# Regrouping a cross attention of 16 heads: query weights folded into the keys, output weights into the values, softmax weights in ten slabs of 128

## The edit

The query weights are turned once, so that per batch G = Wq_h K_h' is made for every head (`key_maps`) and the scores are n1 times G, in 3 wide matmuls per block where there were 8. The last feature of n1 is replaced by ones and its weights by bq; the other rows have the last row subtracted, since the features of n1 sum to zero. Per batch the values are folded with Wo (`value_maps`, 16 matmuls), copied out and packed by DMAs from 16 pieces of 77 rows into 10 slabs of 128. The softmax weights of a block, 1232 columns padded to 1280, are turned in 10 transposes, kept for the whole batch, and `project_out` multiplies them in 10 matmuls of 512 columns. Wo is centred once, so that the output needs no centring matmul. The key copies move from ScalarE (16 small ones) to VectorE (4).

```diff
-                def queries(b):
-                    pe.wait_ge(n_out, b * NORMS + 2)
-                    for a in range(XP):
-                        if a >= 3:
-                            pe.wait_ge(q2_ok, b * XP + a - 2)
-                        pe.matmul(bank[4 + a % 3][:, :], Wq_sb[:, a, :], n1, start=True, stop=True).then_inc(q2_mm, 1)
-
-                def context_values(b):
-                    pe.wait_ge(cb_ok, b + 1)
-                    pe.wait_ge(cen_out, b * CEN + 1)
-                    for j in range(2):
-                        last = pe.matmul((bank[2], bank[7])[j][0:S, :], cb, Wv_sb[:, j * 512:(j + 1) * 512],
-                                         start=True, stop=True)
-                    last.then_inc(vb_mm, 1)
+                def values(b):
+                    for a in range(XP):
+                        last = pe.matmul(bank[6 + a // 4][:, (a % 4) * S:(a % 4 + 1) * S], Wv_sb[:, a * P:(a + 1) * P],
+                                         ctxT[:, b], start=True, stop=True)
+                    last.then_inc(vt_mm, 1)
+
+                def key_maps(b):
+                    pe.wait_ge(kb_ok, b * 4 + 4)
+                    pe.wait_ge(wqt_ok, 2)
+                    pe.wait_ge(once_v, 4)
+                    for j, (a0, na) in enumerate(NP3):
+                        for a in range(na):
+                            last = pe.matmul(bank[(4, 5, 0)[j]][:, a * 2 * S:(a + 1) * 2 * S], WqT[:, a0 + a, :],
+                                             KB[:, a0 + a].rearrange("p x s -> p (x s)"), start=True, stop=True)
+                        last.then_inc(g_mm, 1)
+
+                def value_maps(b, half):
+                    pe.wait_ge(vt_ok, b * 2 + 2)
...
+                    for a in range(4 * half, 4 * half + 4):
+                        for par, rows in enumerate(head_rows):
+                            last = pe.matmul(bank[((6, 7), (1, 2))[half][par]][0:S, (a % 4) * D:(a % 4 + 1) * D],
+                                             VT[rows, a, :], Wo_sb[rows, a, :], start=True, stop=True)
+                    last.then_inc(vo_mm, 1)
 
                 def scores(b, n):
                     if b or n:
                         pe.wait_ge(sub_done, (b * NTB + n) * 3)
+                    if n == 0:
+                        pe.wait_ge(g_ok, b * 3 + 3)
+                        pe.wait_ge(vo_ok, b * 4 + 2)
+                        pe.wait_ge(n1x_ok, b + 1)
                     for j, (a0, na) in enumerate(NP3):
-                        for a in range(na):
-                            last = pe.matmul(bank[4 + j][:, a * 2 * S:(a + 1) * 2 * S],
-                                             Q2[:, a0 + a, n * P:(n + 1) * P],
-                                             KB[:, a0 + a].rearrange("p x s -> p (x s)"), start=True, stop=True)
-                        last.then_inc(sc_mm, 1)
+                        pe.matmul(bank[4 + j][:, 0:2 * na * S], n1x[:, n * P:(n + 1) * P],
+                                  G[:, 2 * a0 * S:2 * (a0 + na) * S], start=True, stop=True).then_inc(sc_mm, 1)
+
+                def turn_weights(b, n):
                     i = b * NTB + n
                     pe.wait_ge(pr_ok, i + 1)
...
+                    for q in range(3):
...
+                        for c in range(4 * q, min(4 * q + 4, NCH)):
+                            last = pe.transpose(bank[TURN_BANK[q]][:, (c % 4) * P:(c % 4 + 1) * P],
+                                                PR_all[:, n % 2, c * P:(c + 1) * P], ident[:, :])
                         last.then_inc(turn_mm, 1)
 
-                def weigh(b, n):
...
-                    for h in range(XH):
-                        a, par = h // 2, h % 2
-                        last = pe.matmul((bank[2], bank[7])[a // 4][DK * par:DK * par + DK, (a % 4) * P:(a % 4 + 1) * P],
-                                         VB[:, h * DK:(h + 1) * DK], PT[:, h, :], start=True, stop=True)
-                    last.then_inc(weigh_mm, 1)
-
                 def project_out(b):
-                    pe.wait_ge(xo_done, (b + 1) * (2 * NTB - 1))
-                    pe.wait_ge(xo_late, b + 1)
-                    for a in range(XP):
-                        last = pe.matmul(bank[0][:, :], Wo_sb[:, a, :], XO[:, a, :], start=a == 0, stop=a == XP - 1)
+                    pe.wait_ge(turned_a, 2 * NTB * (b + 1))
+                    pe.wait_ge(turned_v, NTB * (b + 1))
+                    pe.wait_ge(vo_in, 16 * NPIECE * (b + 1))
+                    for c in range(NCH):
+                        last = pe.matmul(bank[2][:, :], VO[:, c, :], PT(b, c), start=c == 0, stop=c == NCH - 1)
                     last.then_inc(wo_mm, 1)
...
+                def pack_values(b):
+                    sp.wait_ge(tail_set, 6)
+                    sp.wait_ge(wo_mm, b)
+                    for h in range(XH):
+                        sp.wait_ge(vo_ok, b * 4 + 2 * (h // 8) + 2)
+                        for s0, c, p0, n in pieces(h):
+                            sp.dma_start(VO[p0:p0 + n, c, :], VOs[s0:s0 + n, h, :]).then_inc(vo_in, 16)
...
-                        pe.wait_ge(wo_ok, b)
-                        pe.wait_ge(signs, 7)
-                        centre(ao)
...
                         centre(x1)
                         keys(b)
                         mean_square(b, 1)
-                        context_values(b)
+                        values(b)
                         spread_root(b, 1)
-                        queries(b)
...
+                        key_maps(b)
+                        value_maps(b, 0)
+                        value_maps(b, 1)
                         scores(b, 0)
...
                     for n in range(NTB):
                         if now:
-                            turn_weights(b, n, 0)
+                            turn_weights(b, n)
                             if n + 2 < NTB:
                                 scores(b, n + 2)
-                            turn_weights(b, n, 1)
...
+                def keep_keys(b, j):
...
+                    for par, rows in enumerate(head_rows):
+                        ve.tensor_tensor(KB[rows, 4 * j:4 * j + 4, par, :],
+                                         bank[j][rows, 0:4 * S].rearrange("p (a s) -> p a s", s=S),
+                                         vec[rows, at:at + 4].unsqueeze(2).broadcast_to([DK, 4, S]), ALU.add).then_inc(kb_ok, 1)
```

More of the change, by code:

```diff
@@ L1475, in decoder_kernel @@
         NTB = T // P
-        Q2 = late_region([XP, T])
-        XO = Q2
+        HS = XH * S
+        NCH = -(-HS // P)
+        PADDED = NCH * P
+        WqT = late_region([XP, P])
+        VOs = late_region([XH, D])[0:S]
+        PTx = wv_sb[:, :, :, :].rearrange("p a b n -> p (a b n)").rearrange("p (c t) -> p c t", t=T)
         ctxT = region([B, S])
-        cb = region([S])
         KB = region([XP, 2, S])
-        VB = region([XH * DK])[0:S]
-        PR = region([2, XH, S])
-        PT = region([XH, P])[0:S]
+        G = region([XH * S])
+        VT = mask[:, :, :].rearrange("p l t -> p (l t)")[:, 0:XP * S].rearrange("p (a s) -> p a s", s=S)
+        VO = region([NCH, D])
+        PR_all = region([2, PADDED])
         FH = hT[:, :].rearrange("p (f t) -> p f t", f=FT)
@@ L1486, in decoder_kernel @@
         sq, cen, gate, y1, n0, x1, n1 = [region([T]) for _ in range(7)]
+        n1x = late_region([T])
         y_t = region([T])
         sga, sgb, x2, n3 = [late_region([T]) for _ in range(4)]
-        ao, n2 = sgb, sga
+        n2 = sga
         u1_gate, u1_act = FH[0:R, 0], FH[0:R, 1]
@@ L1495, in decoder_kernel @@
         centre_w = region([P])
+        less_last = late_region([P])
+        bias_c = region([1])
+        wo_sum = region([2, XP])
         stat = region([2, NTB])
@@ L1506, in H2, with PR, PT, PT4 @@
             return kT[:, :, row(b)]
+        def PR(n):
+            return PR_all[:, n % 2, 0:HS].rearrange("p (h s) -> p h s", s=S)
+        def PT(b, c):
+            if c >= 2 * HP:
+                return PTx[:, c - 2 * HP]
+            return (qT, kT)[c // HP][:, c % HP, row(b)]
+        def PT4(b, q, n):
+            blk = slice(b * T + n * P, b * T + n * P + P)
+            return (qT[:, :, blk], kT[:, :, blk], PTx[:, :, n * P:(n + 1) * P])[q]
+        def pieces(h):
+            at, left = h * S, S
+            while left:
+                n = min(left, P - at % P)
+                yield S - left, at // P, at % P, n
+                at, left = at + n, left - n
+        NPIECE = sum(len(list(pieces(h))) for h in range(XH))
+        TURN_BANK = (0, 1, 7)
         tw = sem("tail_w")
@@ L1528, in decoder_kernel @@
         NORMS = 4
-        CEN = 3
+        CEN = 2
         TW_FF, TW_Q, TW_K, TW_V, TW_O, TW_SIGN = (16 * n for n in (3, 4, 5, 6, 7, 10))
@@ L1557, in _ @@
                         sp.dma_start(x_nat, x_v[b + 1]).then_inc(x_in, 16)
+                    pack_values(b)
                     if b:
@@ L1564, in _ @@
             def _(gp):
-                gp.memset(KB, 0.0).then_inc(kb_zero, 1)
```

(187 more changed lines are left out.)

39 lines of the change are left out of this document (11 added, 28 removed).

## The program it belongs to

```
# per batch b (4 of them), 512 tokens, width 128, 16 heads of 64, S = 77 context tokens
n1 = layernorm(x1)                       # no gain, no bias
Q  = n1 @ Wq + bq                        # 512 x 1024
K  = ctx[b] @ Wk + bk                    # 77 x 1024
V  = ctx[b] @ Wv + bv                    # 77 x 1024
A  = softmax(Q_h @ K_h.T / 8)            # per head h: 512 x 77
y  = concat_h(A_h @ V_h) @ Wo + bo + n1  # 512 x 128
x2 = layernorm(y) * ln_gamma + ln_beta + x1
```

## The kernel as it stood

| what | value |
|---|---|
| device time, median of 3 runs | 1158.13 us (1151.12 to 1161.43) |
| span of the profiled execution | 1164.9 us |
| TensorE busy, whole span | 1033.8 us, 89% |
| VectorE / ScalarE / GpSimd busy | 60% / 46% / 18% |
| from 847 to 895 us (softmax part of batch 1): TensorE / VectorE / ScalarE busy | 45.84 / 24.18 / 26.91 us |
| the same stretch: granted TensorE clock | 1.00 |
| from 780 to 800 us (softmax part of batch 0): TensorE busy, clock | 16.55 us, 0.83 |
| exponent of a block, ScalarE, 128 x 1232 | 1230 ns |
| sum of a block, VectorE, 128 x 1232 | 1431 ns |
| product with the inverse, GpSimd, 128 x 1232 | 2247 ns |
| a block's copies out of PSUM, VectorE / ScalarE, 77 x 512 | 683 / 588 ns |

### One profiled run, no edit

One profiled execution on the slowest core, in us unless ns is written; L12 is line 12 of the kernel. 1 busy time (PEld: TensorE's weight loads), 2 busy tenths in 40 slices (PEclk: granted clock), 3 DMA queues, 4 the chain that ended last, 5 costly groups with the idle time before them and its releaser, 6 DMA issues. The chain is left out here.

```text
span 1164.9 us, 41298 instructions
## 1 busy us (share of the span) xinstructions
PE 1033.8 (89%) x17266; PEld 696.6 (60%) x17266; DVE 698.7 (60%) x2517; ACT 539.4 (46%) x1564; POOL 207.6 (18%) x390
## 2 busy tenths in 40 slices
PE   7888679999999999999998886998999999899897
PEld 2332257777777777777777773465457456545642
DVE  2787977889888988887776631262335226333510
ACT  7577213555555555555554442343255244425511
POOL 7000101222122212221222102121012002101200
PEclk8999957999999999999999977998999999999989
DMA  3000000000000000000000004000000000000000
GB/s 91 1 0 1 1 2 3 5 4 5 4 5 4 5 4 4 5 4 4 5 27 5 4 3 124 9 1 1 1 10 10 1 10 1 10 1 1 10 1 9
DMA packets 12805, 11.38 MB, mean 10 GB/s; under 512 B 1563, under 2 KB 11407, under 8 KB 12623
## 3 DMA queue, kind: packets, MB, share of 16 engines
q1 hardware_dynamic: 12623, 8.75, 2.5%
HBM read 7.70 MB, written 1.05 MB: 8 GB/s over the span
## 5 line engine op out<-in xcount | busy, mean ns | idle before, releaser
L935 PE MATMUL banks<-work 64*64 64x64 f32 x3072 | 98.1, 234 | 25.4 <-DVE gates L674 12.6
L1285 ACT COPY work<-banks 128x128 f32<-128x128 f32 x160 | 42.8, 268 | 157.9 <-PE banks L970 157.9
L994 PE MATMUL banks<-work 64*64 64x32 f32 x2560 | 109.2, 226 | 5.8 <-ACT work L1351 5.0
L199 DVE SCALAR_TENSOR_TENSOR gates<-mom,gates 128x16 f32<-128x16 f32 x512 | 101.0, 197 | 9.5 <-ACT gates L1258 4.5
L994 PEld LDWEIGHTS banks<-work 64*64 64x64 f32 x2560 | 94.2, 141 | 18.2 <-issue 10.2
L203 DVE SCALAR_TENSOR_TENSOR mom<-gates 128x16 f32<-128x16 f32 x512 | 101.9, 199 | 5.0
L637 DVE COPY_PREDICATED gates<-work,banks 128x256 f32<-128x256 uint32 x192 | 101.9, 531 | 1.1
L935 PEld LDWEIGHTS banks<-work 64*64 64x64 f32 x3072 | 73.0, 139 | 44.1 <-issue 21.8
L608 DVE TENSOR_TENSOR work<-work 128x256 f32<-128x256 f32 x160 | 67.7, 423 | 19.9 <-PE banks L935 19.2
L531 POOL TENSOR_TENSOR mom<-mom 128x4 f32<-128x4 f32 x32 | 7.2, 226 | 391.2 <-ACT work L1330 391.2
L647 DVE TENSOR_TENSOR work<-work,banks 128x128 f32<-128x128 f32 x160 | 45.6, 285 | 49.5 <-PE banks L994 47.2
(11 more groups left out here) (236 smaller groups left out, 2338.3 us busy)
## 6 DMA issues: line engine op xcount, KB each, us to landing
qT<-in_x_dram SPq DMA_DIRECT2D x4, 256.0 KB, 4.1
work<-in_x_dram SPq DMA_DIRECT2D x4, 256.0 KB, 3.1
out_dram<-work SPq DMA_DIRECT2D x4, 256.0 KB, 2.3
gates<-in_w_ff_dram SPq DMA_DIRECT2D x3, 256.0 KB, 3.4
wv_sb<-in_wv_dram SPq DMA_DIRECT2D x1, 512.0 KB, 5.0
work<-in_w_out_dram SPq DMA_DIRECT2D x1, 512.0 KB, 4.0
gates<-in_x_Wq_dram SPq DMA_DIRECT2D x1, 512.0 KB, 5.5
gates<-in_x_Wk_dram SPq DMA_DIRECT2D x1, 512.0 KB, 5.4
```

Source lines behind the costliest of these rows:

```text
L199: ve.scalar_tensor_tensor(mem[:, :, t], neg_mem, -0.9, mem[:, :, t], ALU.mult, ALU.add).then_inc(charged, 1)
L935: last = pe.matmul(level_out(l)[to, a], KS[rows, n.two, hp], late[rows, hp], start=True, stop=True)
L994: last = pe.matmul(packed(psXT, l)[rows, a], Z[rows, l - 1, z], second_half(XT[:, n.two], l)[rows, a], start=True, stop=True)
L1285: ac.copy(first_half(Z[:, l - 1], l), packed(psZX_half, l)).then_inc(z_ok, 1)
```

## Expected

TensorE was taken to set the time where the change acts, until another chain ends the softmax part. Four batches saving 13.0 us give 52, less about 2 once: 1158 - 50 = 1108 us, range 1094 to 1128.

## Timing with the edit

Faster: a run takes 4.1% less time than it did.

The changed kernel takes 1109.11 us (median of four runs, 1108.52 to 1114.58), against 1157.06 us (1151.12 to 1161.43) for the kernel before in the same comparison. The ratio is 0.959, 95% interval 0.9554 to 0.9625. The prediction was 1108 us, range 1094 to 1128. The profiled executions have spans of 1112.8 and 1164.9 us, 52.1 us apart; the medians are 48 us apart.

The account below looks back on a forecast made before the run.

Parts of the forecast that it names:

- 4 rounds of 13.0 us: Whole kernel: each of four batches saves 13.0 us, 52 us in all.
- work done once: Turning the query weights and centring Wo, done once per kernel, was to cost about 2 us.
- first scores to projection: Softmax part of each batch: the stretch was to fall from 43.1 to about 33 us, saving 9.8 us.
- end set by another chain: Softmax part: VectorE's four blocks, exponent waits, GpSimd's product, transposes, copy and handovers were to sum to about 33 us.
- ahead of the first scores: queries gone: Before each batch's scores: maps replace queries, the norm comes a little later behind VectorE's key copies; about 3.9 us saved.
- behind the projection: two matmuls more: After each batch's projection: 1.8 us added for two projection matmuls, 1.1 saved on centring; 0.7 us given back.
- chain of VectorE's four blocks: Softmax part: maxima and subtractions 3.5 us, sum and inverse 1.7, copy 0.7 per block; four blocks 23.6 us.
- a lower clock: Last 350 us of matmuls: half clock for a sixth returns 58 us, ending at 1166 us; chance of slower 0.03.
- ten transposes at 1.5 us: End of each batch's softmax part: the ten transposes of a block were counted at 1.5 us in the other chain.
- The packing DMAs: Value side of each batch: the 25 or so packing DMAs were to have some 30 us before they are needed.

## Afterwards

### Why the prediction was right

**The main cause.** TensorE had less to do in every batch, and it was TensorE's time that set the length of a round. Eight plain matmuls put back where the query matmuls had stood, with no copy on ScalarE, cost 26 us (the ratio to the kernel before went from 0.959 to 0.9816). Some 46 us of copies put back on ScalarE in the softmax part cost nothing that can be measured (0.9606). Both engines had lost 58 us of busy time; TensorE's is what counted. The profiles say the same: the third round is 12.0 us shorter, and TensorE is busy 11.8 us less in it (9.5 from the first scores to the projection, 3.0 between centring x1 and the first scores, 0.7 more behind the projection), while its idle time is nearly the same.

**The size.** The forecast was 4 rounds of 13.0 us, less 2 us of work done once. The profile after has rounds of 89.2, 89.7 and 90.2 us from one output projection to the next, against 101.7 to 103.6 before, so 12.0 to 13.5 us were saved in each; the first projection comes 13.1 us earlier. Its terms:

| part of a batch | forecast | measured, third batch |
|---|---|---|
| first scores to projection: products with the values, six transposes gone; end set by another chain | 43.1 to about 33 us, -9.8 (these two numbers give -10.1) | 43.1 to 34.2, -8.9 (-9.2, -10.0 and -11.3 in the others) |
| ahead of the first scores: queries gone, maps and values by head added | -3.9 | 15.1 to 10.9 us, -4.2 |
| behind the projection: two matmuls more, a centring less | +0.7 | 43.5 to 44.5, +1.0 |

The middle row came out without its working. The terms that the forecast names for TensorE there give only 2.8 us (7.1 of queries and 1.8 of value matmuls gone, 1.8 of values by head, 2.3 of key maps and about 2 of value maps added); the other 1.1 of its 3.9 has no source. The trace shows 3.0 us of TensorE's work saved, and the rest is waits. Before, the queries waited 0.8 us for the normalised input and the first scores 0.8 us for the last query's copy on ScalarE; both waits went. Now the first scores wait for ScalarE's copies of the first half of the value maps, from 933.59 to 934.94 us; TensorE works on the second half in the meantime and idles for 0.5 us of it.

**The two sides.** With the queries and the 8 narrow score matmuls put back and the value side kept, the kernel took 1133.12 us; with the key maps and the wide scores alone, and the value side as before, it took 1132.28. So each brings about half, and the halves add up to the whole within the noise (24 and 25 of 47 us). The value side's half is the net of 9.5 us saved between the first scores and the projection of the third batch and some 2.8 given back around it (1.6 ahead of the first scores, 1.2 behind the projection).

**The other chain.** That the softmax part would end on VectorE, ScalarE and GpSimd rather than on TensorE was right: TensorE now waits 4.0 us in a round for GpSimd's product. That it is a chain of VectorE's four blocks, from first to last (23.6 us and handovers), was the step that failed, and that its sum came out (about 33 us against 33.5 to 34.2) was luck. With the maxima of the last two blocks left out, 3 us of VectorE's work a batch, the kernel took 1108.31 us, not told apart from 1109.11: in the third round it stayed at 30.1 us from the first scores to the last transposes, and only the first round, without another batch's feed-forward, got about 1 us shorter. VectorE is busy for 23.0 of the 34.2 us of the stretch. TensorE's own order, with the other batch's feed-forward in it, happens to be as long until the third block's transposes; only the copy, the sum, the inverse and the product behind them, 4.7 us, wait for nothing of TensorE's.

**The clock.** The way in which the kernel could have ended slower was a lower clock for a TensorE that idles in every round. It came, but it was no more than the kernel before had too: the mean granted clock is 0.953 before and 0.950 after, and in the four stretches from first scores to projection it is 0.92, 0.96, 1.00 and 0.95 before and 0.90, 0.95, 0.93 and 0.96 after. What is new is one gap of some 4 us in every round; in the kernel before TensorE idled 3.5 us in the same stretch of the third batch, spread over several waits, at a clock of 1.00. After 4.03 us of idle time the granted clock was 0.50 for the next 4.9 us of the third round; in the four rounds ten transposes behind the gap took 2.40, 2.39, 2.39 and 1.87 us, where ten in mid-round take 1.09. With four filler matmuls in the gap the clock stayed at 1.00 and the kernel took 1100.41 us (ratio 0.9506, 0.9469 to 0.9543, against 0.959, 0.9554 to 0.9625). So the lower clock behind the gaps costs the changed kernel some 9 us; how much of it fillers would have given back to the kernel before is not shown. The forecast had this in part without naming it: it priced ten transposes at 1.5 us from a mean over both clocks (in the kernel before 8 transposes took 0.87 us in mid-round, but 16 took 3.92 at the end of the first batch). The Trainium skill, in "TensorE: Matmul & The Clock Gate", section "Why this matters for your kernels", advises against long idle gaps between bursts of matmuls, since the array falls back to the lower clock. This trace agrees: 4.03 us idle, then 0.50.

**The packing DMAs.** The 25 or so packing DMAs of a batch never stood ahead of the projection in the chain, as forecast. The work done once cost about 1 us where 2 had been counted: from the last matmuls of the first half of the first feed-forward (736.23 us after, 736.71 before) to the centring of x1 it took 9.9 us instead of 8.8.

### What to carry to other kernels

When two engines lose the same busy time, put each back alone and time it: busy time does not say which one counted. Price a chain step with the waits at its two ends, as the chain of waits shows them, since a stage that goes takes its waits along (here 1.6 us a batch beside 7.1 of queries). And where a saving leaves TensorE idle ahead of a burst, look at the granted clock behind the gap; a few filler matmuls in the gap gave back 9 us here.

### What the runs showed of the hardware

- A transpose of 128 columns takes 0.109 us at full clock (ten in 1.09), while a float32 matmul of 512 columns takes 0.857, which is 0.214 for each 128 of them: per column the transpose is twice as fast. It appears as one instruction, the matmul as two.
- Wide float32 matmuls gained next to nothing over narrow ones: scores in 3 matmuls of 462, 462 and 308 columns take 2.07 us, in 8 of 154 columns 2.10 to 2.12 us. The same number of columns took the same time, within 3%.
- Sixteen matmuls with weights of 64 rows, laid alternately in the two halves of the array, take 1.91 us for 128 columns each, 0.93 ns a column, against 1.7 ns a column for the key maps with 128 rows (2.10 us for 8 x 154). The Trainium skill, in "TensorE: Matmul & The Clock Gate", section "Part 3: Packing small matmuls — row/col tiling", says that such matmuls run side by side. The trace agrees, if by less than a factor of two (0.93 against 1.7).
